# A graph network on one core: written-out order per batch, split neighbour halves, and an output layer-norm from mean squares

### What is the reference?

```python
def _L3_gnn_ref(h, adj_matrix, W, a):
    Wh = einsum('bnf,fo->bno', h, W)
    s1 = Wh @ a[:Fout, 0]
    s2 = Wh @ a[Fout:, 0]
    e = s1[:, :, None] + s2[:, None, :]
    e = where(e >= 0, e, 0.2 * e)
    e = where(adj_matrix[None] == 0, -inf, e)
    attention = softmax(e, axis=-1)
    return einsum('bij,bjo->bio', attention, Wh)

x = _layernorm(x + _L0_gnn_ref(x, adj, ...))   # two convolutions, LSTMs over windows
x = _layernorm(x + _L1_gnn_ref(x, adj, ...))   # h = relu(x w_loop + adj (x w_neigh) + b), twice
x = _layernorm(x + _L2_gnn_ref(x, adj, ...))   # normalised adjacency, two linears with batch norms
x = _layernorm(x + _L3_gnn_ref(x, adj, ...))   # attention, above
```

### What was edited?

- The last stage's single repeated list becomes four long written-out lists, one per engine, each with an order of its own for every batch. At the start, three to four batches are brought forward together (`normal`, `added`, `front_stats`), with free PSUM banks for batches 0 and 1 and with VectorE taking a scaling and a copy of batch 0.
- The weight W3 of the attention is centred over its output features. A row of the output then has mean zero, and the layer-norm needs a mean square alone: one ScalarE Square over 128x1024 and one VectorE row sum replace 8 bn_stats and 8 bn_aggr. GpSimd's four instructions per batch for it become two.
- In the last batch VectorE adds three of the eight masks and does half of the output scaling, and the output leaves in two halves.
- XA, the input of the last stage, lies over the adjacency's high part and is loaded during the stage ahead; the second batch norm's parameters move into the last stage's block, and the Exp table is loaded before it.
- In the trail, the neighbour product, its N1h and its N1l are done in two halves of four node blocks, and the adjacency matmul starts on the first half.

```diff
-        def node_major(bank, features, w, first=True):
-
-            for st in range(NT):
+        def node_major(bank, features, w, first=True, nodes=range(NT)):
+
+            for st in nodes:
                 o = PS[:, bank + st // 4, (st % 4) * P:(st % 4 + 1) * P]
                 mm = nc.tensor.matmul(o, features[:, st * P:(st + 1) * P], w, start=first, stop=True, skip_group_check=True)
...
-                done(nc.vector.tensor_copy(W3[:, 0:D], STG[:, :]))
+                done(nc.vector.tensor_reduce(wm[:, :], STG[:, :], AX_X, ALU.add))
+                done(nc.vector.tensor_scalar(wm[:, :], wm[:, :], 1.0 / D, None, ALU.mult))
+                done(nc.vector.tensor_scalar(W3[:, 0:D], STG[:, :], wm[:, 0:1], None, ALU.subtract))
...
         def pe_trail_neigh(pe, l, layer):
             at.reach(pe, l, (1, 3)[layer])
-            node_major(PT, F1, M[:, 3 + 2 * layer, :]).then_inc(pt.sem, 1)
+            node_major(PT, F1, M[:, 3 + 2 * layer, :], nodes=range(4)).then_inc(first_pe.sem, 1)
+            node_major(PT, F1, M[:, 3 + 2 * layer, :], nodes=range(4, NT)).then_inc(pt.sem, 1)
 
         def pe_trail_conv(pe, l, layer, first, last):
 
             for h in range(2):
                 sources = range(max(first, h * NT) - h * NT, min(last, h * NT + NT - 1) - h * NT + 1)
-                if 0 in sources and h == 0:
+                lower, upper = ([st for st in sources if st // 4 == k] for k in range(2))
+                if h == 0 and 0 in lower:
+                    first_lo.reach(pe, l, layer + 1)
+                if lower:
+                    adj_half(PT, N1h, N1l, h, stop=False, sources=lower)
+                if h == 0 and 4 in upper:
                     dt_.reach(pe, l, (2, 3)[layer])
-                if sources:
-                    adj_half(PT, N1h, N1l, h, stop=False, sources=sources)
+                if upper:
+                    adj_half(PT, N1h, N1l, h, stop=False, sources=upper)
...
+                    first_pe.reach(act, l, 1)
+                    nc.scalar.activation(flat(N1h[:, 0:4, :]), PS[:, PT, :], ACT.Copy).then_inc(first_hi.sem, 1)
                     pt.reach(act, l, 3)
-                    nc.scalar.activation(flat(N1h[:, :, :]), bank2(PT), ACT.Copy).then_inc(at.sem, 1)
+                    nc.scalar.activation(flat(N1h[:, 4:NT, :]), PS[:, PT + 1, :], ACT.Copy).then_inc(at.sem, 1)
...
+                    first_hi.reach(dve, l, 1)
+                    dve_low(flat(N1l[:, 0:4, :]), PS[:, PT, :], flat(N1h[:, 0:4, :])).then_inc(first_lo.sem, 1)
                     at.reach(dve, l, 2)
-                    dve_low(flat(N1l[:, :, :]), bank2(PT), flat(N1h[:, :, :])).then_inc(dt_.sem, 1)
+                    dve_low(flat(N1l[:, 4:NT, :]), PS[:, PT + 1, :], flat(N1h[:, 4:NT, :])).then_inc(dt_.sem, 1)
...
+        XA = nc.alloc_sbuf_tensor_at("XA", [P, B, NT, D], F32, offset=ath_at)
+        VT = nc.alloc_sbuf_tensor_at("VT", [P, NT, T], F32, offset=atl_at)
+        xa_in = Count("xa_in", 1, 16)
...
+                    if n >= 2:
+                        xa_in.reach(sp, n - 3)
+                        sp.dma_start(flat(XA[:, n - 2]), x1_dram[n - 2]).then_inc(xa_in.sem, 16)
+                for b in range(NT - 2, B):
+                    xa_in.reach(sp, b - 1)
+                    sp.dma_start(flat(XA[:, b]), x1_dram[b]).then_inc(xa_in.sem, 16)
...
+                nc.scalar.preload_act_table(ACT.Exp)
...
-        with nc.Block() as block:
-            batch_norm_params(block, [(2, flat(S2[:, :, :]), C_G2, C_BE2)], 10, 2)
...
+        FRONT_BANKS = [(PB, PB + 1), (0, 1)] + [(PF, PF)] * (B - 2)
+        LAST = B - 1
+        LAST_ON_DVE = (2, 4, 6)
...
+                for h in range(2):
+                    if h == 0:
+                        res_ok.reach(sp, LAST, 1)
+                    else:
+                        sp.wait_ge(res_dve, 1)
+                    sp.dma_start(out[LAST, h * HALF:(h + 1) * HALF].rearrange("(t p) d -> p t d", p=P),
+                                 XO[LAST % 2][:, 4 * h:4 * h + 4, :]).then_inc(out_ok.sem, 16)
+                out_ok.reach(sp, B)
...
+                def normal(b, h=None):
+                    zt_pe.reach(act, b - 2)
+                    ns = slice(0, T) if h is None else halves[h]
+                    nc.scalar.activation(Z3[b % 2][:, ns], HW[:, b, ns], ACT.Identity, bias=bnp[:, 2, 4:5],
+                                         scale=bnp[:, 2, 3:4]).then_inc(z_first if h == 0 else z_ok.sem, 1)
...
+                def row_squares(b):
+                    sum_ok.reach(act, b)
+                    out_ok.reach(act, b - 2)
+                    nc.scalar.activation(flat(XO[b % 2][:, :, :]), flat(XR[b % NR][:, :, :]), ACT.Square, scale=1.0 / math.sqrt(D)).then_inc(osq.sem, 1)
...
-                            ins = nc.scalar.activation(XO[b % 2][:, t, :], XR[b % NR][:, t, :], ACT.Identity,
-                                                       bias=SH3[:, BACK, b % 2, t:t + 1], scale=RS3[:, BACK, b % 2, t:t + 1])
-                        ins.then_inc(res_ok.sem, 1)
-
-                for i in range(-8, B):
-                    out_scale(i, 0)
-                    exponential(i + 3, 4)
-                    squares(i + 2)
-                    taken(i + 5)
-                    exponential(i + 3, 5)
-                    exponential(i + 3, 6)
-                    front_scale(i + 6, 0)
-                    exponential(i + 3, 7)
-                    front_scale(i + 6, 1)
-                    out_scale(i + 1, 1)
-                    features(i + 6, 0)
-                    exponential(i + 4, 0)
-                    slopes(i + 5, 0)
-                    features(i + 6, 1)
-                    exponential(i + 4, 1)
-                    exponential(i + 4, 2)
-                    exponential(i + 4, 3)
-                    normal(i + 8)
-                    slopes(i + 5, 1)
+                    oscale.reach(act, b)
+                    for t in range(4 * h, 4 * h + 4):
+                        ins = nc.scalar.activation(XO[b % 2][:, t, :], XR[b % NR][:, t, :], ACT.Copy, scale=ORS3[:, b % 2, t:t + 1])
+                    ins.then_inc(res_ok.sem, 1)
...
+                normal(0, 0)
+                normal(0, 1)
+                normal(1)
+                normal(2)
+                normal(3)
+                front_scale(0, 0)
+                front_scale(1, 0)
+                features(0, 0)
+                front_scale(1, 1)
+                row_terms(0)
+                features_taken(0)
...
+                squares(7)
+                row_squares(7)
+                out_scale(7, 0)
...
                 def out_power(b):
-                    if live(b):
-                        power(b, BACK, ovar, opow, oshift, False)
+                    res_ok.reach(pool, b - 2)
+                    ovar.reach(pool, b)
+                    sum2_ok.reach(pool, b)
+                    ve = OVE3[:, b % 2, :]
+                    nc.gpsimd.tensor_tensor(ve, OV3[:, b % 2, :], SUM2[:, b % 2, :], ALU.add).then_inc(opow.sem, 1)
+                    opow.reach(pool, b)
+                    nc.gpsimd.tensor_tensor(ORS3[:, b % 2, :], ve, neg_half[:, :], ALU.pow).then_inc(oscale.sem, 1)
...
+                mask(7, 1)
+                mask(7, 3)
+                mask(7, 5)
+                mask(7, 7)
+                out_power(5)
+                out_power(6)
+                out_power(7)
...
+                def front_scale(b, h):
+                    fshift.reach(dve, b)
+                    for t in range(4 * h, 4 * h + 4):
+                        ins = nc.vector.tensor_scalar(XA[:, b, t, :], XA[:, b, t, :], RS3[:, b % 2, t:t + 1],
+                                                      SH3[:, b % 2, t:t + 1], ALU.mult, ALU.add)
+                    ins.then_inc(x3_dve, 1)
+
+                def features(b, h):
+                    x3t_pe.reach(dve, b, h + 1)
+                    nc.vector.tensor_copy(F3[b % 2][:, halves[h]], PS[:, FRONT_BANKS[b][h], :]).then_inc(f_dve, 1)
+
+                def mask(b, j):
+                    v_ok.reach(dve, b, j + 1)
+                    nc.vector.tensor_tensor(V[j], V[j], PENT[:, j, :], ALU.add).then_inc(m_dve, 1)
+
+                def out_scale(b, h):
+                    oscale.reach(dve, b)
+                    for t in range(4 * h, 4 * h + 4):
+                        ins = nc.vector.tensor_scalar(XO[b % 2][:, t, :], XR[b % NR][:, t, :], ORS3[:, b % 2, t:t + 1], None, ALU.mult)
+                    ins.then_inc(res_dve, 1)
...
                 def out_stats(b):
...
+                    osq.reach(dve, b)
+                    opow.reach(dve, b - 2)
+                    nc.vector.tensor_reduce(OV3[:, b % 2, :], XO[b % 2][:, :, :], AX_X, ALU.add).then_inc(ovar.sem, 1)
...
+                added(0, 0)
+                added(0, 1)
+                added(1, 0)
+                front_stats(0)
+                added(1, 1)
+                added(2, 0)
+                front_stats(1)
+                added(2, 1)
+                front_scale(0, 1)
```

(296 more changed lines are left out.)

718 lines of the change are left out of this document (455 added, 263 removed).

### What does the profiler show before the change?

How to read it: one execution, slowest core, us unless ns; L and a number is a source line. 1 busy time by engine, 2 the same in 40 slices (tenths; PEclk the granted TensorE clock), 3 DMA queues, 4 the chain that set the end, 5 groups by cost and what they waited for, 6 DMA issues and landing times. The chain is left out here.

```text
span 1217.7 us, 16321 instructions
## 1 busy us (share of the span) xinstructions
PE 1084.5 (89%) x5930; PEld 920.6 (76%) x5930; DVE 729.1 (60%) x1600; ACT 528.4 (43%) x914; POOL 361.8 (30%) x328
## 2 busy tenths in 40 slices
PE   5897899999999999999999979989996568888875
PEld 5676778878878878878878768877883248888875
DVE  6634654564564564564563654634645669999993
ACT  3376343343343343343343433332337156666755
POOL 1100101031031031031030030200716438788985
PEclk9999899999999999999999989999998778889897
DMA  8010000010010010010020000010103320000002
GB/s 262 1 35 1 18 1 1 18 34 0 17 34 0 17 34 0 17 34 0 17 69 0 17 35 18 1 35 18 52 1 103 105 69 1 1 9 28 19 18 70
DMA packets 34684, 36.91 MB, mean 30 GB/s; under 512 B 1309, under 2 KB 29002, under 8 KB 34634
## 3 DMA queue, kind: packets, MB, share of 16 engines
q1 hardware_dynamic: 34512, 36.25, 9.4%
q10 hardware_dynamic: 90, 0.02, 0.0%
q0 software_dynamic: 32, 0.00, 0.0%
HBM read 27.88 MB, written 8.39 MB: 30 GB/s over the span
## 5 line engine op out<-in xcount | busy, mean ns | idle before, releaser
L789 ACT ACTIVATE gate<-PS,cols 128x256 f32<-128x256 f32 (+2 forms) x312 | 155.8, 566 | 208.0 <-PE PS L94 196.7
L1842 PE MATMUL PS<-wh,v 128*128 128x129 f32 x1024 | 137.0, 299 | 14.6 <-DVE xr L1761 11.5
L1842 PEld LDWEIGHTS PS<-wh,v 128*128 128x128 f32 x1024 | 134.0, 215 | 16.0 <-ACT v L1601 13.4
L1685 POOL TENSOR_TENSOR v<-v,PENT 128x1024 f32<-128x1024 f32 x64 | 135.3, 2134 | 19.5 <-DVE v L1744 19.5
L92 PE MATMUL PS<-XSh,WIh 128*128 128x256 f32 (+2 forms) x312 | 116.8, 374 | 16.9 <-DVE XSl L834 7.5
L844 DVE TENSOR_TENSOR IG<-gate 128x256 f32<-128x256 f32 (+2 forms) x48 | 24.0, 499 | 172.5 <-ACT gate L789 172.5
L92 PE MATMUL PS<-ATh,N0h 128*128 128x512 f32 x320 | 126.9, 397 | 0.0
L592 POOL TENSOR_SCALAR VE<-MV 128x8 f32<-128x8 f32 x16 | 6.9, 433 | 400.7 <-DVE MV L534 400.7
L93 PE MATMUL PS<-ATl,N0h 128*128 128x512 f32 x320 | 125.2, 391 | 0.0
L94 PE MATMUL PS<-ATh,N0l 128*128 128x512 f32 x320 | 124.9, 390 | 0.0
L92 PE MATMUL PS<-ATh,N1h 128*128 128x512 f32 x256 | 106.4, 416 | 7.9 <-DVE N1l L871 7.9
(11 more groups left out here) (251 smaller groups left out, 2370.9 us busy)
## 6 DMA issues: line engine op xcount, KB each, us to landing
NAT<-in_adj_dram SPq DMA_DIRECT2D x8, 512.0 KB, 8.5
XL<-in_x_dram SPq DMA_DIRECT2D x8, 512.0 KB, 4.4
x_dram<-Z SPq DMA_DIRECT2D x8, 512.0 KB, 3.0
XA<-x_dram SPq DMA_DIRECT2D x8, 512.0 KB, 3.2
out_dram<-xo SPq DMA_DIRECT2D x8, 512.0 KB, 3.2
XN<-in_x_dram SPq DMA_DIRECT2D x7, 512.0 KB, 3.7
XL<-x_dram SPq DMA_DIRECT2D x4, 512.0 KB, 4.2
Z<-x_dram SPq DMA_DIRECT2D x4, 512.0 KB, 3.9
```

What stands on the lines that cost most here:

```text
L789: nc.scalar.activation(gates[g][:, 0:n], PS[:, g, 0:n], ACT.Tanh if g == GATE_G else ACT.Sigmoid, bias=col(C_LSTM + 4 * (p - 1) + g)).then ...
L1685: nc.gpsimd.tensor_tensor(V[j][:, :], V[j][:, :], PENT[:, j, :], ALU.add).then_inc(m_ok.sem, 1)
L1842: mm = nc.tensor.matmul(att(t), V[j][:, t * P:(t + 1) * P], WH[b % NW][:, j, :], start=(j == 0 and t % 3 == 0), stop=(j == NT - 1), skip_g ...
```

### How fast was the old version?

| | |
|---|---|
| median of 3 runs | 1219.44 us (1218.46 to 1219.93) |
| profiled execution | 1219.49 us, its span 1217.7 us |
| TensorE busy | 1084.5 us (89%) |
| VectorE busy | 729.1 us (60%) |
| ScalarE busy | 528.4 us (43%) |
| GpSimd busy | 361.8 us (30%) |
| 1080 to 1110 us, of 30 us | PE 26.87, DVE 29.93, ACT 22.28, POOL 25.65 |
| 1170 to 1200 us, of 30 us | PE 27.39, DVE 21.95, ACT 17.80, POOL 29.50 |

### Did it help?

The kernel now needs 2.5% less time.

The kernel after the change takes 1189.95 us (median of 4 runs, 1185.31 to 1190.87), the kernel before 1219.31 us in the same comparison: a ratio of 0.9752, with a 95% interval of 0.9726 to 0.9778. The profiled execution took 1190.18 us, its span 1188.4 us (before: 1217.7 us).

A forecast was written before the change was run, and what follows sets the result against it. VectorE was taken to set the pace mid last stage, idling while the pipeline fills and drains. Five terms sum to 32 us, less 3 us given back: 29 us off, 1190 us, range 1179 to 1205 us.

The forecast's parts named there:

- the start: Start of the last stage: batches brought forward together and one block boundary less fill or remove about 12 of 13.4 us idle.
- the tail: From 1203.48 us to the span's end, 14.2 us: shorter statistics and half scalings take off about 2 us.
- the output statistics: Last stage, eight batches: bn_stats and half of bn_aggr, 18.2 us, become row sums of 9.2 us; VectorE loses 9 us.
- the drain: End of the last stage: GpSimd's masks end last; three on VectorE and a non-empty later queue return 4 us net.
- the neighbour product: TensorE waits 7.9 us for N1l where it is otherwise full; the halves should return about 5 us.
- the 3 us that had been given back: Estimated deduction from the 32 us: TensorE and GpSimd, within 15% of full, become the limit in places.

### Why was the prediction right, and where its terms were wrong?

The forecast of 29 us less, 1190 us, was met: 1189.95 us. It added five terms. Two of them held, for the start and the tail of the last stage; the other three, for the output statistics, the drain and the neighbour product, were mis-sized or missed the mechanism. That the sum came out within 0.1 us is luck: what these three missed cancelled. In what follows, times compared between kernels are known to about 4 us, and stretches of a trace are of one execution each.

**The main cause.** Most of the gain is idle time of VectorE that the written-out order removed from the last stage. From the first addition of that stage to its last totals VectorE idled 31.1 us before and 12.3 us after, with the same busy time. Of the 18.8 us that went, 11.7 lie in the first 40 us, 2.7 in the last 20 and 4.4 between. With the written-out order and the old bn_stats put back, the kernel took 1194.3 us and its stretch from the first addition of the last stage to the last totals 225.95 us, against 239.43 before, although VectorE worked 6.4 us more in it. The cheaper statistic adds 4.5 us to that, and the halves of the neighbour product add 8.5 us elsewhere. What is left of 30.2 us (2.48% of 1219.4, the gain by the ratio), about 17 us, goes to the order, the start and the tail together; no run undid the order with all else kept, so this share is a remainder. TensorE's granted clock in this stretch rose from 0.85 to 0.92 of full speed; what of the gain would have come without that is not separated.

**Cheaper statistics, forecast 9 us where VectorE is the limit: the step that failed.** The change replaces eight bn_stats and eight bn_aggr per batch by a Square on ScalarE and one row sum on VectorE. The saving per batch was right, 1.1 us of VectorE. That VectorE sets the pace, so that all of it is gained, was read from 29.93 busy us in 30, and that was wrong for the repeated list. With the statistic alone changed there, the kernel was 0.26% slower than before (1223.2 us), and 0.42% slower (1224.4 us) with the row sum moved away from its wait for ScalarE. The chain of waits of the kernel before shows why (start, us, what):

```profile
1060.77 2.08 DVE xr L1761 x8
1062.85 0.14 issue
1062.99 8.54 PE PS L1842 x48
1071.52 1.79 PE PS L1820 x16
1073.31 1.79 PE PS L1842 x16
1075.10 0.89 PE PS L125 x8
1075.98 0.03 issue
1076.01 0.46 DVE v L1744
```

VectorE mixes batch b; only then may TensorE start the next batch's sums, which need the same PSUM banks. Its list has three sets of sums, a linear layer and a fourth set ahead of the transposes of the shifts, 13 us in all, and the next scores wait for those transposes. Of the 13 us some 3 are the clock, by an estimate: TensorE pauses three times, up to 1.57 us, ahead of these sums, the granted clock is 0.50 (the lower of its two levels) from 1063 to 1069 us, and the 48 matmuls of the three sets take 8.54 us, where 48 of them at a clock of 1.00 took 5.52 us in the kernel after. GpSimd had the shifts ready at 1070.04 us, 5 us before TensorE came to them:

```profile
1069.84 0.20 POOL L1680 TENSOR_TENSOR SHF<-TOP,LOW 128x8 f32<-128x8 f32 x1
```

From the mixing to the next scores, TensorE's queue and VectorE's own work are two branches of nearly the same length, and the output statistics stood in VectorE's. VectorE's branch had 0.4 to 1.2 us to spare in three batches of the middle: VectorE was full because its work just filled TensorE's time. In two others, mixed from 1087.90 and 1114.38 us, the chain of waits stays on VectorE, and it had nothing to spare. Shorter work there mostly becomes a longer wait, 1.9 to 2.6 us in four middle batches where the row sum was moved away. And moved to the other side, between the scores and the mixing, the row sum lengthens the part of the period that VectorE had ahead of the mixing: two middle batches were 27.5 us apart, 27.1 before, and each mixing fell about 1 us further behind. So the two runs show that the saving is worth nothing in the repeated list; with TensorE at full clock there it was not tried, and VectorE's 7.3 us of waits for the transposes are all that this could have given back directly. In the written-out order VectorE waits only 0.3 us for these transposes in the whole stage, and there the same statistic is worth 4.5 us (4.8 us of this stretch in the two traces), half of the forecast. In the stretch up to the last totals seven batches' 1.07 us make 7.5 us; about 1.4 of them went into VectorE's first mask, which met a mask of GpSimd for longer (3.2 us instead of 1.8 with bn_stats put back), and 1.0 into VectorE's waits at the end (8.0 instead of 7.0 us). The Trainium skill, in Perfetto Trace Analysis, section Identifying the Most-Contended Engine, takes the engine with the highest occupancy as the bottleneck and says to optimise it first; VectorE had the highest occupancy there, and the two runs of the repeated list disagree with the rule, by 0.26% and 0.42% the wrong way; the measurement decides. The same page's section Optimization Strategy asks for the gaps of that engine and what blocks it, and that reading, the chain above, is the one that held.

**The start, forecast 12 us of 13.4 us of idle removed: held, as far as idle time shows it.** In the first 40 us from the first addition, VectorE idled 14.6 us before (busy 7.14, 0.89, 10.00 and 7.40 us of four tens) and 2.9 us after (9.17, 7.90, 10.00 and 10.00 from 955 us on). Four batches are brought forward at once, so that one batch's chain over four engines is covered by the others' additions and statistics. The first mixing came only 3.9 us sooner behind the first addition (65.7 instead of 69.7 us). The rest of what was filled is work of later batches done ahead, and returns as shorter distances between them: from the first mixing to the last, 155.7 instead of 170.0 us. No run put back the old start alone. Another 2.15 us less up to the first addition come from one block boundary less and a first half of normalisation.

**The drain, forecast 4 us by three masks on VectorE: not won.** VectorE's idle time in the 20 us ahead of the last totals fell from 10.7 to 8.0 us, but 3.3 us of its work there are the masks themselves. With the masks back on GpSimd the kernel took the same time (1189.26 us, ratios 0.9747 and 0.9752). The forecast had GpSimd's masks end the drain. What ended it, before and after, is TensorE: the sums of the last batch can't start before the batch ahead of it, batch 6, is mixed, and then run in one piece. From the start of that mixing to the last totals it was 18.5 us before (the sums took 16.19) and 19.4 us after (chain of waits after the change):

```profile
1157.20 2.17 DVE xr L2040 x8
1159.37 0.14 issue
1159.50 17.06 PE PS L2295 x128
1176.67 0.16 DVE SUM L2034
```

The mask put ahead of that mixing took 3.2 us instead of 1.2, and TensorE waited 4.6 us for the mixing. Behind this pause the granted clock was 0.66 of full speed from 1155 to 1165 us. With the masks on GpSimd the wait was 2.6 us, the clock 0.83 and the same 128 sums took 16.17 us; 2.9 us were won up to the totals and 1.9 us lost again in the tail, where ScalarE's list has batch 6's Square behind the last batch's last exponential. That exponential waits for GpSimd's last mask, so in this kernel the masks do stand in the chain to the end: moving them to VectorE took them out of it and delayed TensorE instead. A kernel with the masks on GpSimd and this Square ahead was not tried.

**The tail, forecast 2 us less: held.** It is 11.82 us after 14.22, by one Square and one row sum for sixteen small instructions, and by scalings that two engines share.

**The halves of the neighbour product, forecast 5 us: mis-sized.** They are worth 8.5 us (with them undone the kernel took 1198.5 us). The forecast took the 7.9 us of TensorE's waits for N1l, the low part of the product, and gave some back. Those fell by 6.2 us as listed, but the waits that the profile gives to N1l don't hold the whole cost. The stretch up to the first batch norm's aggregate shortened by 8.8 us, of which some 1.5 us is a drop of the granted clock to 0.71 from 800 to 805 us, seen before and not after. The drop also came in a kernel that keeps the halves and loads XA later (0.66 from 790 to 795 us), so it is not theirs; between two kernels that both have it, with and without the halves, the stretch differs by 8.2 us.

**What the forecast left out.** The stage ahead of the last became 2.3 us longer in the profiled execution, which about uses up the 3 us that had been given back for another reason, TensorE and GpSimd as limits. The early loads of XA, the input of the last stage, are not shown to be the cause: with them moved out of it that stage was 1.2 us shorter, but it was as much shorter in a kernel that keeps them (the one with bn_stats put back), and the kernel took 1192.2 us, not shown to differ. About 1 us of the 2.3 us goes with TensorE's clock, which stayed at 0.50 for some 6 us behind the pause of 8.55 us at the stage's start, against some 4 us before; the rest stays open.

### What carries over to other kernels?

A busy share of 99% on one engine doesn't say that its work sets the pace: follow the chain of waits through one period, and if it crosses a second engine's in-order queue, ask how much shorter the first engine's branch may get before it only waits. Here shorter work gave nothing until the calls that hold the other branch were moved too: the same statistic was worth 4.5 us in the written-out order and less than nothing in the repeated list. In a pipeline over few batches (eight here), the fill deserves an order of its own: it removed 11.7 us of VectorE's idle time in the first 40 us. And ask whether the engine of the other branch pauses ahead of its long work: 48 matmuls of TensorE took 8.5 us behind such pauses and 5.5 us without.

### What did the runs show of the hardware?

- A VectorE tensor_tensor with both inputs in SBUF (a mask of the last batch) and a GpSimd tensor_tensor held each other up. Alone such a mask took 1.21 us on VectorE. Started while GpSimd was within one of its own, it ended 1.08 us after GpSimd's end, and took 3.21 and 2.2 us; a GpSimd add over 128x8 that met it took 1.21 instead of 0.20 us. VectorE's timeline first, then GpSimd's, whose four masks end at 1153.63 us:

```profile
1151.50 3.21 DVE L1989 TENSOR_TENSOR VT<-VT,PENT 128x1024 f32<-128x1024 f32 x1
```

```profile
1145.20 8.43 POOL L1875 TENSOR_TENSOR VT<-VT,PENT 128x1024 f32<-128x1024 f32 x4
1153.57 1.21 POOL L1851 TENSOR_TENSOR OVE<-OV,SUM 128x8 f32<-128x8 f32 x1
```

  The Trainium skill, in SBUF — State Buffer, section Who interferes with whom, states that a VectorE instruction with two SBUF inputs contends with a GpSimd instruction that reads SBUF, and calls this contention an exclusive lock. The trace agrees, by the 1.08 us. The scores, whose second input is in PSUM, kept 1.27 us beside the masks of GpSimd.
- A ScalarE scaling of 128x128 took 388 ns with one per-partition operand (scale) and 481 ns with two (scale and bias), so centring the weight also took the bias's 93 ns off each of the 60 that ScalarE still does.
- TensorE's granted clock fell behind its pauses and not at once. In the kernel before it was at 1.00 until 1062 us through two pauses of 0.78 us, 0.50 from 1063 to 1069 us behind one of 1.57 us, and at 1.00 again from 1070 us. The same kind of pause did not always do it: behind 3.0 us of idle time for the same operand it stayed at 1.00 in the kernel after and fell to 0.66, as a mean from 790 to 795 us, in the one with XA loaded in the last stage.
